# Causal attention on one core: keys dealt to the two row tiles in blocks of 64, one triangle matmul per row tile, probabilities rewritten in natural order by GpSimd

### What is the reference?

```python
def _L0_attn_ref(x, Wq, Wkv, null_kv, Wout):      # 16 heads of 64, keys and values are one tensor
    q = (x @ Wq).reshape(b, n, HEADS, DIM_HEAD).transpose(0, 2, 1, 3) * scale
    kv = x @ Wkv
    kv = jnp.concatenate([jnp.broadcast_to(null_kv, (b, 1, DIM_HEAD)), kv], axis=1)
    sim = jnp.einsum('bhid,bjd->bhij', q, kv)
    causal_mask = jnp.triu(jnp.ones((i, j), dtype=bool), k=j - i + 1)
    sim = jnp.where(causal_mask, mask_value, sim)
    attn = jax.nn.softmax(sim.astype(jnp.float32), axis=-1)
    out = jnp.einsum('bhij,bjd->bhid', attn, kv.astype(jnp.float32))
    return out.transpose(0, 2, 1, 3).reshape(b, n, HEADS * DIM_HEAD) @ Wout
x = x + 0.5 * _L0_ffn_ref(_layernorm(x, axis=-1), ...)
x = x + _L0_attn_ref(_layernorm(x, axis=-1), ...)
x = x + 0.5 * _L0_ffn_ref(_layernorm(x, axis=-1), ...)
```

### What does the change do?

Keys are stored per row tile: the upper 64 partitions hold the even blocks of 64 keys (with the null key in front), the lower 64 the odd blocks. The scores of a step are the even blocks, then the odd blocks. The diagonal block of 128 keys so ends one block in each row tile, and each row tile adds its triangle with one bf16 matmul of 64 columns. At the smallest size (qt = 0) the upper tile now has 65 columns and the lower 64, where it was 1 and 128. GpSimd, which multiplied the probabilities in place, now reads them in the dealt order and writes them into a new ring `n_probs` in natural order, from which TensorE transposes. Both rings have 4 entries where the one ring had 8. ScalarE waits for GpSimd's multiplication of four steps before instead of for two transpose counts of eight steps before, and GpSimd waits for the two transpose counts of four steps before. GpSimd's first pair of heads is unrolled out of its loop.

```diff
-    RING = 8
+    RING = 4
...
-        mask_sel = sb("mask_sel", [P, 2, P], BF16)
-        mask_tri = sb("mask_tri", [P, 2, P], BF16)
+        mask_fold = sb("mask_fold", [P, ROWS], BF16)
+        mask_tri = sb("mask_tri", [P, P], BF16)
...
-        k_f = carve([B, KEYS + 1])
+        k_f = carve([B, HALF + 2])
...
         a_probs = carve([RING, KEYS + 3])
+        n_probs = carve([RING, T])
...
-            return 1 if STEPS[t][2] == 0 else (a_keys(t) + 1) // 2
+            return 1 + (STEPS[t][2] + 1) * ROWS
...
-                nc.gpsimd.tensor_scalar(a_probs[:, t % RING, 1:n], a_probs[:, t % RING, 1:n], a_rsum[:, t:t + 1], 1.0,
-                                        ALU.mult, ALU.mult).then_inc(a_normed, 1)
+                if t >= RING or not isinstance(pg, int) or pg >= 1:
+                    for r in range(2):
+                        wait(tr_done[r], NS * pg + t - RING + 1)
+                nc.gpsimd.tensor_scalar(n_probs[:, t % RING, 0:n - 1].rearrange("p (j e k) -> p e j k", e=2, k=ROWS),
+                                        a_probs[:, t % RING, 1:n].rearrange("p (e j k) -> p e j k", e=2, k=ROWS),
+                                        a_rsum[:, t:t + 1], 1.0, ALU.mult, ALU.mult).then_inc(a_normed, 1)
                 wait(a_normed, NS * pg + t + 1)
 
             def attention():
+                for t in range(NS):
+                    normalize(0, 0, 0, t)
                 for b in range(B):
-                    with pool.Fori(0, PAIRS) as i:
+                    with pool.Fori(0 if b else 1, PAIRS) as i:
...
-                    for r in range(2):
-                        act.wait_ge(tr_done[r], NS * pg + t - RING + 1)
+                    act.wait_ge(a_normed, NS * pg + t - RING + 1)
                 nc.scalar.activation(a_probs[:, t % RING, 0:n], a_region(t), ACT.Exp, bias=a_neg_max[:, t:t + 1], accum_out=a_sum[:, t:t + 1]).then_inc(a_exp, 1)
...
-                nc.vector.tensor_copy(k_f[:, b, 1 + h * HALF:1 + (h + 1) * HALF],
-                                      ps[:, PV_BANK if b else K_BANK + h, :]).then_inc(kv_free, 1)
+                for e in range(2):
+                    rows = slice(e * ROWS, (e + 1) * ROWS)
+                    ins = nc.vector.tensor_copy(
+                        k_f[rows, b, 1 + h * HALF // 2:1 + (h + 1) * HALF // 2].rearrange("p (j k) -> p j k", k=ROWS),
+                        ps[rows, PV_BANK if b else K_BANK + h, :].rearrange("p (j e k) -> p j e k", e=2, k=ROWS)[:, :, e, :])
+                ins.then_inc(kv_free, 1)
...
                 nc.tensor.matmul(ps[:, mid, HALF - split + head:HALF], q_s[0:AD, par, hh, cols], k_f[0:AD, b, head:split],
-                                 start=True, stop=True)
-                nc.tensor.matmul(ps[:, mid + 1, 0:n - split], q_s[AD:P, par, hh, cols], k_f[AD:P, b, split:n], start=True, stop=False)
+                                 start=True, stop=False)
+                nc.tensor.matmul(ps[:, mid + 1, 0:n - split], q_s[AD:P, par, hh, cols], k_f[AD:P, b, 1:1 + n - split], start=True, stop=False)
                 if head:
                     nc.tensor.matmul(ps[:, bank, HALF - head:HALF], q_s[0:AD, par, hh, cols], k_f[0:AD, b, 0:head], start=True, stop=True)
-                m0 = 1 + qt * P - split
-                for k in (1, 0):
-                    ins = nc.tensor.matmul(ps[:, mid + 1, m0 + k * ROWS:n - split], mask_sel[AD:P, k, :], mask_tri[AD:P, k, k * ROWS:P],
-                                           start=False, stop=k == 0)
+                nc.tensor.matmul(ps[:, mid, HALF - ROWS:HALF], mask_tri[0:AD, :], mask_fold[0:AD, :], start=False, stop=True)
+                ins = nc.tensor.matmul(ps[:, mid + 1, n - split - ROWS:n - split], mask_tri[AD:P, :], mask_fold[AD:P, :],
+                                       start=False, stop=True)
                 ins.then_inc(a_scores, 1)
...
-                                                  a_probs[rows, t % RING, 1 + kt * P:1 + (kt + 1) * P], ident[rows, rows])
+                                                  n_probs[rows, t % RING, kt * P:(kt + 1) * P], ident[rows, rows])
```

More of the change, by code:

```diff
@@ L472, in wait @@
                 pool.sem_inc(pool_waited, 1)
-            nc.gpsimd.memset(mask_tri[:, :, :], 0.0).then_inc(const_ready, 1)
-            nc.gpsimd.memset(mask_sel[:, :, :], 1.0).then_inc(const_ready, 1)
+            nc.gpsimd.memset(mask_tri[:, :], MASKED).then_inc(const_ready, 1)
+            nc.gpsimd.tensor_copy(mask_fold[0:ROWS, :], ident[0:ROWS, 0:ROWS]).then_inc(const_ready, 1)
             nc.gpsimd.memset(null_sel[:, :], 0.0).then_inc(const_ready, 1)
             pool.wait_ge(const_ready, 8)
[L479 to L482, removed]
+            nc.gpsimd.affine_select(out=mask_tri[:, :], in_=mask_tri[:, :], compare_op=ALU.is_gt, fill=0.0, base=0,
+                                    pattern=[[-1, P]], channel_multiplier=1).then_inc(const_ready, 1)
+            pool.wait_ge(const_ready, 9)
+            nc.gpsimd.tensor_copy(mask_fold[ROWS:P, :], ident[ROWS:P, ROWS:P]).then_inc(const_ready, 1)
             pool.wait_ge(const_ready, 10)
@@ L974, in keys_in @@
                 dve.wait_ge(kv_done, 2 * b + h + 1)
-                nc.vector.tensor_copy(k_f[:, b, 1 + h * HALF:1 + (h + 1) * HALF],
-                                      ps[:, PV_BANK if b else K_BANK + h, :]).then_inc(kv_free, 1)
+                for e in range(2):
[4 more added lines that the diff above has]
+                ins.then_inc(kv_free, 1)
                 if h == 1:
-                    nc.vector.tensor_copy(k_f[:, b, 0:1], null_col[:, :]).then_inc(keys_ready, 1)
+                    nc.vector.tensor_copy(k_f[0:AD, b, 0:1], null_col[0:AD, :]).then_inc(keys_ready, 1)
             def query_1(pg, par, h):
```

### What does the profiler show before the change?

How to read it: one execution, slowest core, us unless ns; L and a number is a source line. 1 busy time by engine, 2 the same in 40 slices (tenths; PEclk the granted TensorE clock), 3 DMA queues, 4 the chain that set the end, 5 groups by cost and what they waited for, 6 DMA issues and landing times. The chain is left out here.

```text
span 1334.9 us, 32622 instructions
## 1 busy us (share of the span) xinstructions
PE 1195.5 (90%) x10992; PEld 515.8 (39%) x10992; DVE 1069.3 (80%) x1745; ACT 921.0 (69%) x1943; POOL 337.1 (25%) x777
## 2 busy tenths in 40 slices
PE   4599999999977999999989999998959999999996
PEld 2122222222244555555575555554722222222223
DVE  6899999999976767666635776766488999999997
ACT  3189999988945666666625666665327999998894
POOL 4300000002003444444413444445220000000200
PEclk9689999999998999999989999998967999999998
DMA  4711212353110000000100000000232212145322
GB/s 109 215 46 46 64 53 70 78 91 81 45 44 19 19 20 19 20 19 19 25 13 19 19 19 19 19 17 1 95 95 80 58 54 64 47 93 92 76 49 63
DMA packets 53808, 70.03 MB, mean 52 GB/s; under 512 B 21264, under 2 KB 31440, under 8 KB 53712
## 3 DMA queue, kind: packets, MB, share of 16 engines
q1 hardware_dynamic: 53712, 68.75, 20.9%
HBM read 37.79 MB, written 22.54 MB: 45 GB/s over the span
## 5 line engine op out<-in xcount | busy, mean ns | idle before, releaser
L920 DVE TENSOR_REDUCE neg_max<-ps 128x1 f32<-128x1024 f32 x512 | 591.5, 1216 | 25.6 <-PE ps L1188 23.7
L756 ACT ACTIVATE arena<-ps 128x512 f32<-128x512 f32 x1024 | 545.4, 598 | 85.8 <-PE ps L1203 73.5
L1203 PE MATMUL ps<-arena 50*128 50x512 bf16 x1024 | 323.9, 388 | 15.9 <-ACT arena L756 9.9
L1219 PE MATMUL ps<-arena 128*32 128x256 f32 (+1 forms) x3584 | 316.7, 425 | 8.6 <-ACT arena L756 3.1
L1188 PE MATMUL ps<-arena 48*128 48x512 bf16 x1024 | 298.4, 397 | 15.2 <-DVE neg_max L920 14.2
L992 DVE TENSOR_REDUCE a_neg_max<-ps 128x1 f32<-128x129 f32 (+7 forms) x256 | 192.3, 751 | 140.8 <-PE ps L1327 138.6
L683 ACT ACTIVATE arena<-ps 128x64 f32<-128x64 f32 (+7 forms) x256 | 104.4, 408 | 179.5 <-PE ps L1341 179.3
L677 ACT ACTIVATE arena<-ps,a_neg_max 128x129 f32<-128x129 f32 (+7 forms) x256 | 189.6, 741 | 33.5 <-DVE a_neg_max L992 31.6
L1320 PE MATMUL ps<-arena 64*128 64x321 f32 (+7 forms) x512 | 189.7, 451 | 7.4 <-ACT arena L677 5.2
L1322 PE MATMUL ps<-arena 64*128 64x128 f32 (+6 forms) x512 | 193.5, 459 | 0.0
L592 POOL TENSOR_SCALAR arena<-arena,a_rsum 128x128 f32<-128x128 f32 (+7 forms) x256 | 191.2, 747 | 0.0
(11 more groups left out here) (118 smaller groups left out, 888.7 us busy)
## 6 DMA issues: line engine op xcount, KB each, us to landing
arena<-stack_dram SPq DMA_DIRECT2D x128, 192.0 KB, 3.3
stack_dram<-arena SPq DMA_DIRECT2D x48, 256.0 KB, 3.5
o_dram<-arena SPq DMA_DIRECT2D x32, 256.0 KB, 2.1
arena<-arena SPq DMA_DIRECT2D x32, 256.0 KB, 3.6
arena<-o_dram SPq DMA_DIRECT2D x30, 256.0 KB, 4.2
arena<-max_dram SPq DMA_DIRECT2D x256, 1.0 KB
x<-in_L_attn_x SPq DMA_DIRECT2D x2, 512.0 KB, 4.8
max_dram<-max_T SPq DMA_DIRECT2D x64, 8.0 KB, 1.6
```

What stands on the lines that cost most here:

```text
L756: nc.scalar.activation(probs[:, t, :], ps[:, EXP_BANK[t], :], ACT.Exp, scale=F_SCALE).then_inc(probs_ready, 1)
L920: nc.vector.tensor_reduce(neg_max[:, g, t:t + 1], ps[:, bank:bank + 2, :].rearrange("p a b -> p (a b)"), AX, ALU.max, negate=True).then_in ...
L1203: ins = nc.tensor.matmul(ps[:, bank, :], stack[rows, g, 1, kt * P:(kt + 1) * P], stack[rows, g, 0, h * HALF:(h + 1) * HALF], start=True, s ...
L1219: ins = nc.tensor.matmul(ps[row:row + 32, PV_BANK, cols], v_unit[:, g, t // 2, :], probs[:, t, cols], start=j == 0 and c0 == 0 and g % 2 == 0,
```

### How long did it take before?

| | before |
|---|---|
| median of three runs | 1330.54 us |
| the profiled execution's own time | 1336.74 us |
| its span, first to last instruction | 1334.9 us |
| mean granted TensorE clock | 0.953 |
| busy over the span: PE / VectorE / ScalarE / GpSimd | 90% / 80% / 69% / 25% |
| first and last start of a triangle matmul (the attention stage) | 398.8 us, 918.9 us |
| 560 to 600 us (attention): PE / VectorE / ScalarE / GpSimd | 37.85 / 27.06 / 24.68 / 18.42 us of 40 us |

### What happened to the run time?

About level: a run takes 0.3% less time than it did.

| | before | after |
|---|---|---|
| median of twenty runs | 1331.13 us | 1327.31 us |
| after / before | | 0.997, 95% interval 0.996 to 0.9979 |
| the profiled execution's own time | 1336.74 us | 1325.41 us |
| span | 1334.9 us | 1323.7 us |
| a pair of heads in the steady stretch | 30.39 us | 30.01 us |

What follows compares the result with a forecast made beforehand. TensorE was taken to set the attention's pace, with the round through VectorE and ScalarE binding some steps. Savings of 13.6 and 2.1 us made 15.7, 70% of it 11 us, giving 1319.5 us, between 1309 and 1333.

Steps and rivals of the forecast that it cites:

- 53 ns a step, from the columns: Attention, lower row tile's triangle matmuls: streamed columns shrink from 80 ns to 27, 53 ns a step, 13.6 us over 256 steps.
- At the smallest size twice 33 ns more: Smallest-size scores, lower tile from 128 columns to 64: about 33 ns per pass, two passes, 2.1 us over 32 steps.
- 70% of it reaches the end: Whole kernel: of 15.7 us saved, 11 us arrive, since the round through VectorE and ScalarE binds some steps.
- GpSimd has room, the shorter rings cost nothing: Attention: GpSimd idles 212 of 380 us, so two more waits and 64-element pieces fit; shorter rings' waits are already met.
- counter-case: GpSimd's step 0.3 us longer ahead of a quarter of transposes: 19 us against 11, kernel 1338 us; slower given 0.10.

### Why the prediction had the direction right and the size wrong

**The main cause, with its number.** The forecast was 11 us and the gain is 3.8. The largest error is the price of the triangle matmuls. A step (one head and 128 queries, 16 steps to a pair of heads) in which TensorE sets the pace got 28 to 31 ns shorter and not 53, since the columns taken from the last triangle matmul had lain beside the next weight load. So a steady pair of heads gained 0.38 us and not 0.69, 6.1 us over 16 pairs. And some 2.4 us of that are given back once, near the end of the program, where a store finishes late beside a load of instructions. That makes 6.1 - 2.4 = 3.7 us. Both terms are read from one trace of each kernel, and the interval of the measured gain, 2.8 to 5.3 us, is wider than their agreement with 3.8. Of the 7.2 us missed, the prices of the columns are about 4.4 (15.7 us forecast and 9.4 found, both at 70%), the share that reaches the end is 0.5, and the end of the program is 2.4.

**"53 ns a step, from the columns": the term that was mis-sized.** The forecast took the removed columns of the lower row tile by the slope of matmul durations, 80 ns shrinking to 27. At the two steps of larger size where TensorE sets the pace alone, the change saved 28 and 31 ns. With the triangle left out altogether these steps lost 91 and 92 ns, so what remains of it, one 64-column matmul in each row tile, still costs about 62 ns and not 27. The start times in the lower row tile show where the rest went (medians over 12 steady pairs, in ns from the first score matmul of step 3):

| step 3, lower row tile | before | after | without triangle |
|---|---|---|---|
| first triangle matmul (64 columns) | 546 | 546 | |
| second triangle matmul (128 columns) | 574 | | |
| weight load of the transposition behind it | 575 | 547 | 328 |
| that transposition | 628 | 574 | 545 |
| next matmul of all 128 rows | 779 | 751 | 690 |

From the first triangle matmul to the transposition it was 82 ns and is now 28: the columns do give the 54 ns that were forecast. But the next matmul of all rows, where both row tiles must be done, starts only 28 ns earlier. It keeps its distance not from the transposition but from the transposition's weight load: 204 ns in both kernels. And this load starts when the last triangle matmul starts, within 2 ns, with 128 columns in that matmul as with 64. So the change gains the start of the last triangle matmul, 574 to 546, which is the 64-column matmul that stood ahead of it. Cutting the last one from 128 columns to 64 gains nothing, because those columns lay beside the weight load. At step 5, with three transpositions in each row tile, it is the same: the load starts at 362 and now 334, and the matmul of all rows follows 331 and 329 ns after it. TensorE in the kernel before, from the second pass of step 3's scores (L1322, lower row tile) over the triangle (L1327) to the transpositions (L1341, the upper row tile's first) and the next matmul of all rows (L1357), timeline from 534.30 to 534.80 us:
```profile
534.14 0.38 PE L1322 MATMUL ps<-arena 64*128 64x256 f32 x1
534.35 0.22 PE L1341 MATMUL ps<-ident,arena 64*128 64x64 f32 x1
534.35 0.24 PE L1327 MATMUL ps<-mask_tri,mask_sel 64*128 64x64 bf16 x2
534.44 0.22 PE L1341 MATMUL ps<-ident,arena 64*128 64x64 f32 x1
534.59 0.65 PE L1357 MATMUL ps<-arena 128*64 128x512 f32 x2
```
The weight load of the lower tile's transposition:
```profile
534.38 0.14 PEld L1341 LDWEIGHTS ps<-ident,arena 64*128 64x128 f32 x1
```
The same of the kernel after (L1331, L1334 and L1335, L1349, L1365), from 533.59 to 534.10 us:
```profile
533.42 0.38 PE L1331 MATMUL ps<-arena 64*128 64x256 f32 x1
533.63 0.19 PE L1334 MATMUL ps<-mask_fold,mask_tri 64*128 64x64 bf16 x1
533.64 0.19 PE L1335 MATMUL ps<-mask_fold,mask_tri 64*128 64x64 bf16 x1
533.66 0.26 PE L1349 MATMUL ps<-ident,arena 64*128 64x64 f32 x2
533.85 0.65 PE L1365 MATMUL ps<-arena 128*64 128x512 f32 x2
```
The weight loads of its two transpositions, upper and lower row tile, from 533.63 us on:
```profile
533.63 0.14 PEld L1349 LDWEIGHTS ps<-ident,arena 64*128 64x128 f32 x2
```
The matmul that the upper row tile gained costs nothing at these steps: before, the upper tile began its last transposition 91 ns (step 3) and 96 ns (step 5) ahead of the lower, beside the lower tile's triangle, and now the two run level. The kernel with only TensorE's part of the change has the same start times to 2 ns. All this is read from start times; no run changed the columns of the last triangle matmul alone. The Trainium skill, "TensorEngine Tiling (Array Packing)", section "Key Properties", says that different tiles can execute weight loads and matmuls in parallel; the upper tile's transposition and the lower tile's triangle, both at 534.35 us, agree.

**"At the smallest size twice 33 ns more": too large too.** The forecast had 119 ns for each of these steps, 53 of them from the triangle and 66 from the scores. Measured are 83 and 85. At the second of them the lower tile's first triangle matmul starts 54 ns earlier (332 and now 278 ns from the first score matmul), which is the scores' part, 27 ns a pass and not 33; the rest, some 30 ns, is the triangle's, as at the larger sizes. Together the two terms were put at 15.7 us. If all 14 larger steps are worth the 30 ns measured at two of them, 14 of 30 ns and 2 of 84 make 0.59 us a pair, 9.4 us. This is nearly the whole miss inside the loop, 0.27 of 0.31 us a pair.

**"70% of it reaches the end": about right.** Of this 0.59 us a pair 0.38 arrive, 64%. From step 1 to 3 the gain is 2 ns, and from step 12 to the next pair's step 0 there is a loss of 9 ns: TensorE arrives earlier and waits longer. The transposes ahead of step 3's scores and what they waited for, kernel before:
```profile
532.11 0.71 PE L1341 MATMUL ps<-ident,arena 64*128 64x64 f32 x16 [0.26 <-DVE arena L1003]
```
Kernel after:
```profile
531.40 0.71 PE L1349 MATMUL ps<-ident,arena 64*128 64x64 f32 x16 [0.35 <-DVE arena L1012]
```
The wait in the bracket grew by 0.09 us, which is what TensorE had saved before this point. With the whole triangle removed the pair gained 0.70 us of 1.47 possible. That VectorE holds the last four steps is shown by a run: with the maximum taken over half the columns they took 7.53 us and not 8.15, and the change was then worth 50 ns in them. But the pair as a whole gained only 0.32 us from the change there, since steps 6 to 11 now swallowed more; what holds those was not separated.

**"GpSimd has room, the shorter rings cost nothing": right in the loop.** GpSimd's step became 0.09 us longer from its first to its second operation, by the two waits (0.16 and 0.25 us). With GpSimd's part alone (the rewriting in natural order, the rings of 4, the two waits) a pair took 30.38 us against 30.39; with TensorE's part alone 30.01, as with both; with the whole change but without the two waits 30.01. The forecast's counter-case was that a longer GpSimd step would hold the transposes back. It did not happen, although the transposes' idle time put down to GpSimd doubled from 12.9 to 24.5 us of 380. That label misleads. With TensorE's part alone, where nothing changed on GpSimd in the attention, the row shows the same 24.1 us:
```profile
L1340 PEld LDWEIGHTS ps<-ident,arena 64*128 64x128 f32 x1712 | 70.8, 138 | 50.7 <-POOL arena L592 24.1 <-issue 23.9
```
What the transposes waited for shows in one of them. VectorE in the kernel after, where the transposes of step 11 wait:
```profile
552.12 0.96 DVE L1001 TENSOR_REDUCE a_neg_max<-ps 128x1 f32<-128x769 f32 x1
552.99 0.68 DVE L1017 TENSOR_SCALAR arena<-ps 128x512 f32<-128x512 f32 x1
553.59 0.61 DVE L1012 COPY arena<-ps 128x448 f32<-128x448 f32 x1
```
GpSimd:
```profile
552.67 1.12 POOL L596 TENSOR_SCALAR arena<-arena,a_rsum 128x1024 f32<-128x1024 f32 x1
```
TensorE:
```profile
554.31 0.71 PE L1349 MATMUL ps<-ident,arena 64*128 64x64 f32 x16 [0.64 <-POOL arena L596]
```
GpSimd had been done at 553.79. VectorE's copy, which frees the transposes' PSUM bank, ends at 554.20, and the weight load of the first transpose starts at 554.27. The transposes wait for both; the one that ended last is VectorE, which works without a gap through that stretch.

**What the forecast did not have: 2.4 us near the end of the program.** With TensorE's part alone the kernel took 1323.90 us against 1331.23; with GpSimd's part alone 1334.07, although its pairs were unchanged; the whole change without GpSimd's two waits took 1325.07. From the start of the last row maximum of the last stage to the end, the five kernels without the full GpSimd part (before, TensorE's part alone, the whole change without the two waits, before without triangle, before with the short maximum) took 36.8 to 37.5 us, the three with it 39.2 to 39.5; the means are 2.4 us apart. The kernels before and after themselves are 2.0 apart, since what follows the wait shown below happened to take 25.0 us before and 24.5 after. The waits of the DMA queue show the place. Kernel before, 1299 to 1312 us (who waited, for what, us, times, longest), and the issue (KB, us to landing):
```profile
SPq L375 <- DMA o_dram<-arena: 1.8, 1, 1.8
SPq L343 <- DMA max_dram<-max_T: 1.1, 1, 1.1
```
```profile
q1 hardware_dynamic: 512, 0.54, 15.5%
q8 instruction: 1, 0.02, 0.5%
...
o_dram<-arena SPq DMA_DIRECT2D x1, 256.0 KB, 2.3
```
Kernel after, 1286 to 1299 us:
```profile
SPq L376 <- DMA o_dram<-arena: 3.6, 1, 3.6
SPq L344 <- DMA max_dram<-max_T: 1.7, 1, 1.7
```
```profile
q1 hardware_dynamic: 512, 0.54, 16.6%
q8 instruction: 1, 0.02, 0.6%
q14 instruction: 1, 0.01, 0.2%
...
o_dram<-arena SPq DMA_DIRECT2D x1, 256.0 KB, 4.1
```
A 256 KB store lands after 4.1 us and not 2.3, and VectorE, which needs what is read back from it, waits 6.27 us and not 3.76 (6.3 to 6.7 us in the three kernels, 3.7 to 4.0 in the five). Kernel before:
```profile
1309.85 0.69 DVE L940 TENSOR_TENSOR arena<-arena 112x512 f32<-112x512 f32 x1 [3.76 <-DMA arena<-o_dram]
```
Kernel after:
```profile
1299.15 0.69 DVE L945 TENSOR_TENSOR arena<-arena 112x512 f32<-112x512 f32 x1 [6.27 <-DMA arena<-o_dram]
```
The start times of the packets tell why. Before, the store's last packet began at 1305.48 us and a 16 KB packet of instructions at 1305.65, behind it. After, the store began at 1292.09 and the 16 KB packet at 1292.38, in its midst, and it took 1.34 us, until 1293.72. By 1292.80, 120 of 128 packets of the store had begun, the last 8 only from 1293.71 to 1294.67. The 8 are the share of one DMA engine if 16 of them divide 128 packets evenly; which engine carried which packet the trace does not say. Ahead of it stands an 8 KB packet of instructions at 1287.36, which the kernel before does not have; by its side the small store of the maxima took 0.6 us longer, and so the large one came later by 0.66 us and met the 16 KB packet. All three kernels with the full GpSimd part have this extra packet and the late last 8 packets, none of the other five has either. The extra packet comes with the code of the first pair unrolled and two more waits a step; with the waits left out it was gone. A run with the waits and without the unrolling was not made, so it is not shown that it takes both. For which engine the instructions are the profile does not say. The Trainium skill, "DMA: Bandwidth & Descriptors", section "Queues, rings and completion order", has each DMA engine turn between its queues a whole packet at a time; eight packets of one transfer held behind one large packet of another queue agree with it.

### What carries over to other kernels?

Price a small matmul by what its removal changes between two points where all row tiles stand level, not by its columns. The columns may lie beside the next weight load and cost nothing more, as the start times show for the last triangle matmul here. Ask for each step which engine comes last, and check the engine that a wait names against the end of its work, since a wait for two things can carry the wrong name. For a change of some microseconds, compare the repeating unit within a trace, then look once at the ends of the program: code made longer on an engine that has room can still shift a load of instructions into a transfer on which the end depends.

### What did the runs show of the hardware that was not expected?

- A 16 KB packet of instructions that began 0.3 us into a 256 KB store held that store's last 8 of 128 packets back, and it landed after 4.1 us where it took 2.3 without the collision; VectorE behind it waited 6.3 to 6.7 us in three kernels with such a collision and 3.7 to 4.0 in five without.
- The weight load of a transposition started within 2 ns of the start of the last triangle matmul ahead of it, and the next matmul of all rows 204 ns after that load at step 3, with 128 columns in that triangle matmul and with 64. A 64-column bf16 triangle matmul in each of two row tiles costs 62 ns of TensorE's time, where 64 columns come to 27 ns by the slope of the durations.
- The steady pair of heads repeats to 0.02 us within a trace and between traces of kernels that agree in TensorE's part (30.01, 30.01 and 30.01 us), while whole executions of one kernel spread over 6 us (1325.12 to 1331.4). The batch switch alone took 53.2 us at 2.4 GHz throughout, and 58.3 us in both traces in which part of it ran at 1.2 GHz for some 10 us.
